# Expert products in three f32r passes on split operands instead of one f32 product

## The edit

The gate, up and down weights of the experts are no longer loaded whole by SyncE. GpSimd fetches them in 16 pieces (8 experts, gate and up together, then down), with two staging buffers, and splits each into a high part (a cast to f32r) and a low part (the rest). It does so in the router block, behind its split of the shared weights. In the expert block each f32 product becomes three f32r products for each chunk: high times low weights, low times high, high times high. To have the operands in two parts, ScalarE copies each transposed tile out of PSUM as the high part, and VectorE subtracts it for the low part, where VectorE made one plain copy before. To make room, the zero source is half as large (34 issues for 17), and the ring of hidden tiles in the shared expert has 8 places for 12.

```diff
-        wgu = sbG("wgu", [CH, 2, E, 2 * FH], F32)
-        wde = sbG("wde", [CH, 2, E, C], F32)
+        wgu_hi = sbG("wgu_hi", [CH, 2, E, 2 * FH], F32R)
+        wgu_lo = sbG("wgu_lo", [CH, 2, E, 2 * FH], F32R)
+        wde_hi = sbG("wde_hi", [CH, 2, E, C], F32R)
+        wde_lo = sbG("wde_lo", [CH, 2, E, C], F32R)
...
-            zero = sb8("zero8", [P, 8, C], F32)
+            zero = sb8("zero8", [P, 4, C], F32)
...
+            rawe = [sb8(f"rawe{k}", [CH, 2, 2 * FH], F32) for k in range(2)]
...
-                    sp.dma_start(wgu[:, :, :, :].rearrange("p c e f -> p c (e f)"), wgu_e).then_inc(s_we, 16)
-                    sp.dma_start(wde[:, :, :, :].rearrange("p c e f -> p c (e f)"), wd_e).then_inc(s_we, 16)
...
-                        for k in range(2):
-                            sp.dma_start(xs_scr[ds(b * (16 * P) + k * 8 * P, 8 * P), :].rearrange("(t p) c -> p t c", p=P),
+                        for k in range(4):
+                            sp.dma_start(xs_scr[ds(b * (16 * P) + k * 4 * P, 4 * P), :].rearrange("(t p) c -> p t c", p=P),
                                          zero[:, :, :]).then_inc(s_zd, 16)
-                    sp.dma_start(xs_scr[16 * 8 * P:NE * P, :].rearrange("(t p) c -> p t c", p=P),
-                                 zero[:, :, :]).then_inc(s_zd, 16)
+                    for k in range(2):
+                        sp.dma_start(xs_scr[(16 * 8 + 4 * k) * P:(16 * 8 + 4 * k + 4) * P, :]
+                                     .rearrange("(t p) c -> p t c", p=P), zero[:, :, :]).then_inc(s_zd, 16)
...
+                    def fetch(k):
+                        w, width = (wgu_e, 2 * FH) if k < E else (wd_e, C)
+                        if k >= 2:
+                            g.wait_ge(s_el, 2 * k - 2)
+                        e = k % E
+                        g.dma_start(rawe[k % 2][:, :, 0:width], w[:, :, e * width:(e + 1) * width]).then_inc(s_rw[k % 2], 16)
+                    fetch(0)
+                    fetch(1)
+                    for k in range(2 * E):
+                        hi, lo, width = (wgu_hi, wgu_lo, 2 * FH) if k < E else (wde_hi, wde_lo, C)
+                        raw_k = rawe[k % 2][:, :, 0:width]
+                        g.wait_ge(s_rw[k % 2], k // 2 * 16 + 16)
+                        g.tensor_copy(hi[:, :, k % E, :], raw_k).then_inc(s_el, 1)
+                        g.wait_ge(s_el, 2 * k + 1)
+                        g.tensor_tensor(lo[:, :, k % E, :], raw_k, hi[:, :, k % E, :].bitcast(F32),
+                                        ALU.subtract).then_inc(s_el, 1)
+                        if k + 2 < 2 * E:
+                            fetch(k + 2)
                     g.wait_ge(s_wh, 4)
+                    g.wait_ge(s_el, 4 * E)
...
-                RING = 2 * ST
+                RING = ST + 2
...
-                            if step >= 2:
-
-                                v.wait_ge(s_y, steps + step - 1)
+                            if n >= RING:
+
+                                v.wait_ge(s_y, steps + step - (1 if m < 2 else 0))
...
+                            low = wgu_lo
                             for c in range(2):
-                                ins = pe.matmul(gup[m][:, 0:2 * FH], xc[:, m, c, :],
-                                                wgu[:, c, ds(e, 1), :].rearrange("p a f -> p (a f)"),
-                                                start=(c == 0), stop=(c == 1))
+                                for x, w in ((xhi, low), (xlo, wgu_hi), (xhi, wgu_hi)):
+                                    ins = pe.matmul(gup[m][:, 0:2 * FH], x[:, m, c, :],
+                                                    w[:, c, ds(e, 1), :].rearrange("p a f -> p (a f)"),
+                                                    start=(c == 0 and w is low), stop=(c == 1 and x is xhi and w is wgu_hi))
...
+                            low = wde_lo
                             for c in range(2):
-                                ins = pe.matmul(yps[m][:, 0:C], hc[:, m, c, :],
-                                                wde[:, c, ds(e, 1), :].rearrange("p a f -> p (a f)"),
-                                                start=(c == 0), stop=(c == 1))
+                                for h, w in ((hhi, low), (hlo, wde_hi), (hhi, wde_hi)):
+                                    ins = pe.matmul(yps[m][:, 0:C], h[:, m, c, :],
+                                                    w[:, c, ds(e, 1), :].rearrange("p a f -> p (a f)"),
+                                                    start=(c == 0 and w is low), stop=(c == 1 and h is hhi and w is wde_hi))
...
                 @block.scalar
                 def _(act):
                     def step(i, n, on):
+                        if on(XT):
+                            m = n % 2
+                            act.wait_ge(s_xt, tile(i, n, XT) + 1)
+
+                            wait_from(act, s_e_gu, tile(i, n, XT) - 1)
+                            act.activation(xhi[:, m, :, :], tpx[m][:, :, 0:P], ACT.Copy).then_inc(s_xh, 1)
                         if on(GU):
                             m = (n - GU) % 2
                             act.wait_ge(s_e_gu, tile(i, n, GU) + 1)
 
                             wait_from(act, s_hd, tile(i, n, GU) - 1)
                             act.activation(gs[:, m, :], gup[m][:, 0:FH], ACT.Silu).then_inc(s_e_sil, 1)
-                    pipelined(step, act, GU)
+                        if on(HT):
+                            m = (n - HT) % 2
+                            act.wait_ge(s_ht, tile(i, n, HT) + 1)
+
+                            wait_from(act, s_e_y, tile(i, n, HT) - 1)
+                            act.activation(hhi[:, m, :, :], tph[m][:, :, 0:P], ACT.Copy).then_inc(s_ehh, 1)
+                    pipelined(step, act, HT)
 
                 @block.vector
                 def _(v):
                     def step(i, n, on):
                         if on(XT):
                             m = n % 2
-                            v.wait_ge(s_xt, tile(i, n, XT) + 1)
+                            v.wait_ge(s_xh, tile(i, n, XT) + 1)
 
                             wait_from(v, s_e_gu, tile(i, n, XT) - 1)
-                            v.tensor_copy(xc[:, m, :, :], tpx[m][:, :, 0:P]).then_inc(s_xe, 1)
-                        if on(HT):
-                            m = (n - HT) % 2
-                            v.wait_ge(s_ht, tile(i, n, HT) + 1)
-
-                            wait_from(v, s_e_y, tile(i, n, HT) - 1)
-                            v.tensor_copy(hc[:, m, :, :], tph[m][:, :, 0:P]).then_inc(s_he, 1)
+                            v.tensor_tensor(xlo[:, m, :, :], tpx[m][:, :, 0:P], xhi[:, m, :, :].bitcast(F32),
+                                            ALU.subtract).then_inc(s_xe, 1)
                         if on(GU):
                             m = (n - GU) % 2
                             v.wait_ge(s_e_sil, tile(i, n, GU) + 1)
 
                             wait_from(v, s_ht, tile(i, n, GU) - 1)
                             v.tensor_tensor(hd[:, m, :], gs[:, m, :], gup[m][:, FH:2 * FH], ALU.mult).then_inc(s_hd, 1)
+                        if on(HT):
+                            m = (n - HT) % 2
+                            v.wait_ge(s_ehh, tile(i, n, HT) + 1)
+
+                            wait_from(v, s_e_y, tile(i, n, HT) - 1)
+                            v.tensor_tensor(hlo[:, m, :, :], tph[m][:, :, 0:P], hhi[:, m, :, :].bitcast(F32),
+                                            ALU.subtract).then_inc(s_he, 1)
```

More of the change, by code:

```diff
@@ L1270, in tower_kernel @@
             s_ch = sem8("r_chain")
-            s_var = sem8("r_variances")
-            s_std = sem8("r_std")
+            s_var = sem8("r_variances_and_logits")
+            s_std = sem8("r_std_and_exp")
             s_xn = sem8("r_xn")
@@ L1279, in tower_kernel @@
             s_w = [sem8(f"r_weights{k}") for k in range(2)]
-            s_we = sem8("r_expert_weights")
+            s_we = sem8("r_down_weights")
+            s_rw = [sem8(f"r_expert_weights{k}") for k in range(2)]
+            s_el = sem8("r_expert_weights_split")
+            rawe = [sb8(f"rawe{k}", [CH, 2, 2 * FH], F32) for k in range(2)]
             s_wh = sem8("r_weights_split")
-            s_ex = sem8("r_exp_in")
-            s_exd = sem8("r_exp_out")
             s_zd = sem8("r_slots_cleared")
@@ L1305, in _ @@
                                          xT[:, k, :, :, :].rearrange("p c t n -> p c (t n)")).then_inc(s_st[k], 16)
-                        for k in range(2):
-                            sp.dma_start(xs_scr[ds(b * (16 * P) + k * 8 * P, 8 * P), :].rearrange("(t p) c -> p t c", p=P),
+                        for k in range(4):
+                            sp.dma_start(xs_scr[ds(b * (16 * P) + k * 4 * P, 4 * P), :].rearrange("(t p) c -> p t c", p=P),
                                          zero[:, :, :]).then_inc(s_zd, 16)
-                    sp.dma_start(xs_scr[16 * 8 * P:NE * P, :].rearrange("(t p) c -> p t c", p=P),
```

(30 more changed lines are left out.)

## The program it belongs to

```python
probs = jax.nn.softmax(x @ router_w, axis=-1)
gates, idx = jax.lax.top_k(probs, 2)
gates = gates / jnp.sum(gates, axis=-1, keepdims=True)
dense_g = jnp.sum(jax.nn.one_hot(idx, 8, dtype=x.dtype) * gates[..., None], axis=-2)
g = jax.nn.silu(jnp.einsum('bsd,edh->bseh', x, w_gate))
u = jnp.einsum('bsd,edh->bseh', x, w_up)
expert_out = jnp.einsum('bseh,ehd->bsed', g * u, w_down)
routed = jnp.einsum('bse,bsed->bsd', dense_g, expert_out)
shared = jax.nn.silu(x @ ws_gate) * (x @ ws_up) @ ws_down
alpha = jax.nn.sigmoid(x @ sg_w + sg_b)
return alpha * shared + (1.0 - alpha) * routed
```

## The kernel as it stood

| what | value |
|---|---|
| time, median of 3 | 5541.57 us |
| profiled execution | 5542.66 us, span 5541.0 us |
| PE busy in the span | 4260.8 us (77%) |
| DVE busy in the span | 4676.6 us (84%) |
| ACT busy in the span | 3637.5 us (66%) |
| POOL busy in the span | 777.3 us (14%) |
| PE busy, 5000 to 5300 us (inside the expert block) | 296.75 us of 300 |
| DVE busy, 5000 to 5300 us | 158.82 us |
| ACT busy, 5000 to 5300 us | 38.42 us |
| granted PE clock, 5000 to 5300 us | 1.00 |
| granted PE clock, mean of the span | 0.606 |

### Profiler output for the unedited kernel

How to read it: one execution, slowest core, us unless ns; L and a number is a source line. 1 busy time by engine, 2 the same in 40 slices (tenths; PEclk the granted TensorE clock), 3 DMA queues, 4 the chain that set the end, 5 groups by cost and what they waited for, 6 DMA issues and landing times. The chain is left out here.

```text
span 5541.0 us, 82135 instructions
## 1 busy us (share of the span) xinstructions
PE 4260.8 (77%) x17294; PEld 1576.0 (28%) x17295; DVE 4676.6 (84%) x11286; ACT 3637.5 (66%) x4115; POOL 777.3 (14%) x949
## 2 busy tenths in 40 slices
PE   1157678778688888888888888888888644699999
PEld 0022111111122222222222222222222113686678
DVE  4682799999999999999999999999999976535555
ACT  1126444444399999999999999999999712111111
POOL 6300122222100000000000000000000000350035
PEclk9996555555555555555555555555555555799999
DMA  3202000000033333333333333333333304322233
GB/s 61 41 0 37 14 7 7 7 7 7 5 62 73 72 72 73 72 72 73 72 73 73 73 72 72 72 72 72 72 72 72 65 0 126 107 67 76 77 94 102
DMA packets 914358, 324.83 MB, mean 59 GB/s; under 512 B 828481, under 2 KB 901282, under 8 KB 914018
## 3 DMA queue, kind: packets, MB, share of 16 engines
q1 hardware_dynamic: 892802, 280.13, 24.0%
q0 software_dynamic: 21504, 44.07, 3.3%
HBM read 64.52 MB, written 58.20 MB: 22 GB/s over the span
## 5 line engine op out<-in xcount | busy, mean ns | idle before, releaser
L912 PE MATMUL rem<-lev,ident 128*128 128x512 f16 x1536 | 941.4, 613 | 453.4 <-ACT sq L948 278.1
L1015 DVE SCALAR_TENSOR_TENSOR ex<-sq,sc,pw 128x1024 f32<-128x1024 f32 x768 | 984.8, 1282 | 50.0 <-ACT sq L948 50.0
L913 PE MATMUL rem<-halv,mident 128*128 128x512 f16 x1536 | 971.6, 633 | 0.0
L973 ACT ACTIVATE lnp<-ex,esum 128x1024 f32<-128x1024 f32 x768 | 881.7, 1148 | 0.0
L948 ACT ACTIVATE sq<-rem,sc 128x1024 f32<-128x1024 f32 x768 | 855.0, 1113 | 23.3 <-PE rem L913 4.0
L922 PE MATMUL scp<-st 16*128 16x512 f16 x1536 | 790.0, 616 | 26.4 <-DMA st<-qk_scr 26.4
L955 ACT ACTIVATE rat<-lnp 128x1024 uint16<-128x1024 f32 x768 | 809.8, 1054 | 0.1
L654 ACT ACTIVATE dab<-sdf 128x1024 f32<-128x1024 f32 x384 | 393.2, 1024 | 509.2 <-PE sdf L632 509.2
L965 ACT ACTIVATE a<-scp,nbst,sc 128x1024 int16<-128x1024 f32 x480 | 575.8, 1200 | 3.1 <-PE scp L922 3.1
L680 DVE CUSTOM_DVE_ANT_0 sums<-sps,dab 128x512 f32<-128x512 f32 x768 | 501.8, 695 | 17.8 <-ACT dab L654 17.8
L632 PE MATMUL sps<-kpair,st 16*128 16x512 f16 x768 | 396.5, 617 | 124.8 <-DVE rn L683 124.8
(11 more groups left out here) (262 smaller groups left out, 5412.9 us busy)
## 6 DMA issues: line engine op xcount, KB each, us to landing
xs_scr<-zero SPq DMA_DIRECT2D x17, 768.0 KB, 6.7
xr<-xs_scr SPq DMA_DIRECT2D x136, 96.0 KB, 1.9
ys_scr<-yo SPq DMA_DIRECT2D x136, 96.0 KB, 1.6
trb<-rmu SPq DMA_TRANSPOSE x768, 3.1
qk_scr<-qk SPq DMA_DIRECT2D x128, 48.0 KB, 1.7
st<-qk_scr SPq DMA_DIRECT2D x96, 64.0 KB, 2.0
st<-qk_scr POOLq DMA_DIRECT2D x96, 64.0 KB, 2.3
x_scr<-xT SPq DMA_DIRECT2D x16, 384.0 KB, 3.5
```

The costliest lines, as they stand in the source:

```text
L912: pe.matmul(rem[:, cs], ident16[:, :], lev[m % 4][:, cs], start=True, stop=False)
L913: ins = pe.matmul(rem[:, cs], mident[:, :], halv[m % 4][:, cs], start=False, stop=True)
L973: act.activation(lnp[m % 2][:, :], ex[m % 2][:, :], ACT.Ln, scale=esum[m % 4][:, 1:2]).then_inc(s_ln, 1)
L1015: v.scalar_tensor_tensor(out=ex[m % 2][:, :], in0=sq[m % 2][:, :], scalar=s(KAPPA), in1=pw2[m % 2][:, :].bitcast(BF16), op0=ALU.add, op1=A ...
```

## Forecast, written ahead of the run

The prediction took TensorE's busy time to bound the expert block. From 5541.6 us it took off 50 for shorter products and added 8 for the router block, giving 5500 us, range 5478 to 5550.

## On the chip

The kernel now needs 1.4% more time.

The kernel became slower: 5618.76 us (median of 4 runs, 5615.32 to 5620.24) for 5542.27 us of the kernel before on the same chip. The ratio is 1.0135, with a 95% interval of 1.0118 to 1.0153, so 76.5 us were added.

What follows compares the result with a forecast made beforehand.

Steps and rivals of the forecast that it cites:

- TensorE sets the pace, it is busy 99%: Expert block: TensorE was taken as the limit, busy 99%, at 2.51 us a tile, 341 us for 136 tiles.
- Array time per tile: Expert block, TensorE: six products at 384 columns 1.04 us for 1.39, six at 192 0.63 for 0.65; tile about 2.14 us.
- the narrow product: Expert block, down: an f32r product at 192 columns might take 0.325 us, tile 3.46 us, kernel near 5678 us; no separate chance.
- the weight loads: Expert block, down: narrow products bound by their load at 0.16 us would leave about 5545 us; no separate chance.
- the gain on offer: Expert block: a tile costs 0.37 us less, which over 136 tiles takes 50 us off the path.
- No new wait was expected: Expert block: ScalarE and VectorE stay under 1.6 us of work a tile, with about 1 us of pipeline slack.
- The router block: Router block: about 30 us of new GpSimd splits hold up VectorE's normalising, adding about 8 us.
- The smaller zero source and the shorter ring: Zero source and shared expert's hidden ring: cost nothing, as the down product freeing a place stands ahead on TensorE anyway.

## Looking back

### Why the prediction was wrong

The prediction was 5500 us with a range of 5478 to 5550, and faster with a chance of 0.74. The kernel took 5618.76 us for 5542.27.

**The main cause.** TensorE's instruction stream, not its array, sets the pace of the expert block, and the change lengthened it. High and low weights are two tensors, so each of the four chunks of a tile needs a second address worked out from the expert's number: one more register step of 32 ns, which keeps the stream for about 0.12 us. With that step alone taken out (all three products on the high weights, 12 products and both loads kept) the kernel took 5544.37 us, 74.4 us less, and the tile fell from 3.07 to 2.55 us. The trace fits the sum: 4 x 0.116 us for the steps, and 0.07 us because the load of the number ahead of the down product took 0.43 us to its next step for 0.36 before, make 0.53 us, for 3.10 - 2.57 us measured in the same middle stretch (5100 to 5300 us) of both kernels. The longer chain through ScalarE and VectorE and the 12 products for 4 stayed in the run without that step, so neither is the cause.

**"TensorE sets the pace, it is busy 99%": this step failed.** The kernel before was itself bound by the stream. Its sequencer made no pause: from 5100 to 5260 us no wait started more than 0.16 us after the step ahead of it. Without its two loads of the expert's number per tile and without register addresses, plain f32 took 5515.69 us for 5541.3 and 2.384 us a tile for 2.57, and there a wait started up to 1.73 us after the step ahead. The 99% came from rows that reach past the start of the next one: a row of the gate and up product is 486 ns long, where four of them took 1.39 us, 347 ns each, and 1.29 us with the lighter stream. Such overlaps cover short gaps. The Trainium skill, "Perfetto Trace Analysis", section "Tensor Engine Instruction (MATMUL, LD_WEIGHTS)", says that the end of a TensorE row is estimated and not observed. The traces agree that a busy share added up from such rows is no measure of what is left to gain: 99% before, with 25.6 us to be had from a lighter stream.

**Array time per tile: right in its sum after the change, wrong before it.** Forecast were 0.173 us a product at 384 columns and 0.105 us at 192, and 2.14 us a tile. Measured were 0.17 and 0.11 us, and with the loads and register addresses taken out 2.144 us a tile. That the sum agrees so closely is luck: the six gate and up products took 1.13 us for 1.04 and the six down products 0.73 for 0.63, since the first of each six took 0.26 and 0.17 us, and the two transposes took 0.14 us each for 0.24 and 0.23. Still, neither the narrow product, which was the feared way to the slower side, nor the weight loads were the trouble. But the array's need before was 2.384 us and not 2.51, so the gain on offer was 0.24 us a tile and not 0.37, or 33 us and not 50. Without loads and register addresses in both kernels, split operands took 5488.18 us and plain f32 5515.69: 27.5 us faster, with the router's loss inside.

**No new wait was expected: true of the engines, and beside the point.** ScalarE and VectorE did take up the longer chain from PSUM (high part, then low part): the 2.144 us a tile were reached with that chain in place. What was not counted is that the stream grew by steps that are no matmuls.

**The router block.** An added 8 us was reckoned, because VectorE would be held up beside GpSimd's splits of the weights; about 4 us were measured (160.0 to 163.8 us). The mechanism was right, its size half: the 64 normalisations of VectorE took 574 ns in the mean for 379 before, since they were held up beside GpSimd's splits. That added 12.1 us to their busy time (24.2 to 36.3 us), but the idle time before them shrank by 8.6 us (51.7 to 43.1 us), which the forecast hadn't allowed for. The Trainium skill, "SBUF — State Buffer", section "SBUF: two separate sides", says that GpSimd and a VectorE instruction in a two-port mode (or one with two inputs from SBUF) share a pair of ports by an exclusive lock, which the first to start holds for its whole instruction. The trace agrees, with two normalisations that took 2.00 us beside a subtraction of 1.79 us, for 0.85 us before. The smaller zero source and the shorter ring were put at nothing, and nothing clear was measured: the first half of the shared expert took 200.0 us before, 201.4 after, and 199.9 in the changed kernel without loads and register addresses.

**What the loads themselves cost.** One load for two gave 5517.64 us, a third load 5696.34 us: 0.70 and 0.58 us a tile. Both loads kept but fixed weight addresses gave 5495.43 us. So loads and address arithmetic add up in one stream. Without the address arithmetic alone the tile took 2.18 us, near the array's own 2.14.

**Left open.** Why the load ahead of the down product took longer after the change isn't known. A layout with high and low weights in one tensor, or a number kept in a register from one product to the other, wasn't tried.

### What to carry to other kernels

Where matmuls take their addresses from a register, count the instruction stream as an engine of its own: list the sequencer's steps of one tile with their starts, and see whether they leave a gap. If they do not, shorter products win nothing, and a second tensor behind the same index can cost more than the array gives back (here 4 steps, 0.46 us a tile, for 0.24 us). A busy share near 100% on TensorE with products of 100 to 350 ns is no proof that the array is the limit.

### What the runs showed of the hardware

- A register step, an assertion or a wait of 18 to 51 ns on TensorE's sequencer keeps the stream for 0.08 to 0.13 us. A load of one number from SBUF keeps it 0.36 us, up to 0.43 us in the mean ahead of the down product after the change, and the step of 151 ns that follows it 0.21 us. A branch back in the loop takes 0.27 us.
- The matmuls between these steps add nearly nothing to the stream: from one FUSED_REGOPS to the next it was 0.127 us with one f32 product between them, and from an ALU_OP to the next step 0.116 us with two f32r products between, 0.094 us with none.
- An f32r product of 96 rows and 192 columns, with its own weight load of 128 columns, takes 0.11 us at the upper clock, and one of 384 columns 0.17 us, behind a product of the same width. The first behind a transpose took 0.17 and 0.26 us.
